# Loading the experts of a batch by kind, with one semaphore for each kind

## The diff under test

The two expert numbers are loaded into registers first. The two transfers of expA are issued one after the other, then the two of expB. Each kind has its own semaphore. `middle` waits for the expA transfers alone, `experts_out` for those of expB, and VectorE's `gate` of the next batch for both.

```diff
-        experts_landed, stored = sem("experts_landed"), sem("stored")
+        experts_A_landed, experts_B_landed, stored = sem("experts_A_landed"), sem("experts_B_landed"), sem("stored")
...
-                for n in range(2):
-                    e = eng.value_load(topi[0:1, n:n + 1], min_val=0, max_val=E - 1)
+                chosen = [eng.value_load(topi[0:1, n:n + 1], min_val=0, max_val=E - 1) for n in range(2)]
+                for n, e in enumerate(chosen):
                     eng.dma_start(ya[:, :, n * R:(n + 1) * R],
                                   expA[bass.ds(e, 1), :, :].rearrange("o p (c r) -> (o p) c r", r=R)
-                                  ).then_inc(experts_landed, 16)
+                                  ).then_inc(experts_A_landed, 16)
+                for n, e in enumerate(chosen):
                     eng.dma_start(yb[n * R:(n + 1) * R, :],
                                   expB[bass.ds(e, 1), :, :].rearrange("o p n -> (o p) n")
-                                  ).then_inc(experts_landed, 16)
+                                  ).then_inc(experts_B_landed, 16)
...
             def middle(b):
-                go.wait_ge(experts_landed, 64 * (b + 1))
+                go.wait_ge(experts_A_landed, 32 * (b + 1))
...
             def experts_out(b):
                 go.wait_ge(mid_scaled, b + 1)
+                go.wait_ge(experts_B_landed, 32 * (b + 1))
...
             def gate(b):
...
                 if b:
-                    go.wait_ge(experts_landed, 64 * b)
+                    go.wait_ge(experts_A_landed, 32 * b)
+                    go.wait_ge(experts_B_landed, 32 * b)
```

## What the kernel has to compute

```python
def reference(x, ctx_1024, ...):
    x = x + xattn(layernorm(x), ctx_1024)      # softmax(h @ ctx.T) @ ctx
    x = x + attn(layernorm(x), Wq_down, Wk_down, Wv_down, ...)   # causal, 16 heads
    x = x + ffn(layernorm(x), Wr, A, Bw)
    return x

def ffn(x, Wr, A, Bw):
    gates = _gates(x[:, 0, :], Wr)              # top 2 of 8, softmax over the two
    mid = jnp.einsum('blh,erh->belr', x, A)     # A: (8, 64, 512)
    expert_out = jnp.einsum('belr,ehr->belh', mid, Bw)   # Bw: (8, 512, 64)
    weighted = jnp.einsum('be,belh->blh', gates, expert_out)
    return x + weighted
```

## The kernel as it stood

| | |
|---|---|
| median of 3 runs | 831.65 us (827.7 to 833.45) |
| the profiled execution, and its span | 827.07 us, 825.0 us |
| TensorE matmul / VectorE / ScalarE / GpSimd busy | 93% / 83% / 64% / 35% |
| chain that ended last | PE 67%, DVE 18%, ACT 4%, DMA 4%, issue 3%, SyncE's queue 2% |
| expA transfers | 32 of 128 KB, 2.8 us median from issue to landing |
| expB transfers | 32 of 128 KB, 3.2 us median from issue to landing |

### One profiled run, no edit

How to read it: one execution, slowest core, us unless ns; L and a number is a source line. 1 busy time by engine, 2 the same in 40 slices (tenths; PEclk the granted TensorE clock), 3 DMA queues, 4 the chain that set the end, 5 groups by cost and what they waited for, 6 DMA issues and landing times.

```text
span 825.0 us, 13940 instructions
## 1 busy us (share of the span) xinstructions
PE 765.9 (93%) x4760; PEld 627.5 (76%) x4760; DVE 685.6 (83%) x1775; ACT 524.0 (64%) x959; POOL 288.4 (35%) x182
## 2 busy tenths in 40 slices
PE   8999898999999999999989899998999899898975
PEld 7988786878778787877868787886878687686754
DVE  4668988989888888989899898999989897988662
ACT  4665947757584866759385766758585775747240
POOL 1113333353425245442434434343334435132210
PEclk9999999999999999999999999999999999999998
DMA  8996656765667566556657556565656645554011
GB/s 303 312 321 243 203 178 196 224 200 177 191 217 222 187 206 215 188 171 216 192 193 236 197 193 192 191 203 192 229 188 211 218 152 190 175 166 171 1 39 39
DMA packets 63446, 159.67 MB, mean 194 GB/s; under 512 B 22288, under 2 KB 22544, under 8 KB 63376
## 3 DMA queue, kind: packets, MB, share of 16 engines
q1 hardware_dynamic: 62944, 158.36, 57.5%
q10 hardware_dynamic: 432, 0.43, 0.1%
HBM read 154.57 MB, written 4.19 MB: 192 GB/s over the span
## 4 chain that ended last, share of the span: by engine, by line
PE 67%; DVE 18%; ACT 4%; DMA 4%; issue 3%; SPq 2%; POOL 0%; DVEq 0%; ACTq 0%
PE bank_self L304 6%; PE bank_self L306 6%; PE bank_self L305 6%; PE bank_scores L334 6%; PE bank_scores L331 6%; PE bank_scores L332 6%; PE bank_cross_out L357 5%; DVE ctx_low L647 5%; PE bank_cross_out L360 5%; PE bank_cross_out L358 5%; DVE bank_self L755 4%; PE bank_transposed L297 3%; PE bank_self L297 3%; PE bank_scores L297 3%; DMA ctx_raw<-ctxN 2%
## 5 line engine op out<-in xcount | busy, mean ns | idle before, releaser
L502 ACT ACTIVATE ctx_high<-ctx_raw 128x1024 fp32r<-128x1024 f32 x256 | 269.0, 1072 | 101.5 <-PE bank_scores L334 66.9
L866 POOL TENSOR_TENSOR ctx_low<-ctx_raw,ctx_high 128x1024 fp32r<-128x1024 f32 x64 | 172.0, 2688 | 322.8 <-ACT ctx_high L502 322.8
L647 DVE TENSOR_TENSOR ctx_low<-ctx_raw,ctx_high 128x1024 fp32r<-128x1024 f32 x192 | 248.6, 1303 | 13.4 <-ACT ctx_high L502 13.0
L357 PE MATMUL bank_cross_out<-ctx_high,cross_probT_high 128*128 128x512 f32 x256 | 110.4, 431 | 11.6 <-DVE cross_probT_low L689 11.6
L331 PE MATMUL bank_scores<-ctx_high,cross_qT_high 128*128 128x512 f32 x256 | 107.1, 418 | 0.4 <-DVE cross_qT_low L664 0.4
L360 PE MATMUL bank_cross_out<-ctx_low,cross_probT_high 128*128 128x512 f32 x256 | 101.9, 398 | 1.0 <-DVE ctx_low L647 1.0
L358 PE MATMUL bank_cross_out<-ctx_high,cross_probT_low 128*128 128x512 f32 x256 | 100.9, 394 | 0.0
L334 PE MATMUL bank_scores<-ctx_low,cross_qT_high 128*128 128x512 f32 x256 | 100.2, 391 | 0.0
L332 PE MATMUL bank_scores<-ctx_high,cross_qT_low 128*128 128x512 f32 x256 | 99.9, 390 | 0.0
L304 PE MATMUL bank_self<-wqkv_high,tokensT_high 128*128 128x512 f32 x192 | 76.2, 397 | 0.5 <-DVE tokensT_low L725 0.5
L584 ACT ACTIVATE self_scores<-bank_self,self_max 128x128 f32<-128x128 f32 x256 | 73.5, 401 | 3.4 <-DVE self_max L755 3.4
(11 more groups left out here) (129 smaller groups left out, 1513.4 us busy)
## 6 DMA issues: line engine op xcount, KB each, us to landing
ctx_raw<-ctxT SPq DMA_DIRECT2D x128, 512.0 KB, 4.1
ctx_raw<-ctxN SPq DMA_DIRECT2D x128, 512.0 KB, 4.5
ctx_raw<-wdT SPq DMA_DIRECT2D x12, 512.0 KB, 5.6
x_in<-x SPq DMA_DIRECT2D x16, 256.0 KB, 2.7
expert_A<-expA SPq DMA_DIRECT2D x32, 128.0 KB, 2.8
expert_B<-expB SPq DMA_DIRECT2D x32, 128.0 KB, 3.2
out<-x_normed_third SPq DMA_DIRECT2D x16, 256.0 KB, 2.3
ctx_raw<-wc SPq DMA_DIRECT2D x2, 512.0 KB, 5.1
```

Of the source, the lines that this page charges most:

```text
L357: eng.matmul(bank_o[:, :], ph, vh, start=g == 0 and tile == 0, stop=False)
L502: eng.activation(hi[:, n % SPLIT, :], raw[:, slot, :], ACT.Copy).then_inc(ctx_high, 1)
L647: eng.tensor_tensor(lo[:, n % SPLIT, :], raw[:, C_PLACE[n] % RAW, :], f32(hi[:, n % SPLIT, :]), ALU.subtract).then_inc(low_dve, 1)
L866: eng.tensor_tensor(lo[:, n % SPLIT, :], raw[:, C_PLACE[n] % RAW, :], f32(hi[:, n % SPLIT, :]), ALU.subtract).then_inc(low_pool, 1)
```

## Timing with the edit

Change in run time: -0.64%.

| | before | after |
|---|---|---|
| median of 20 runs | 833.4 us (827.7 to 836.96) | 827.46 us (823.75 to 832.22) |
| ratio, 95% interval | | 0.9936 (0.9914 to 0.9958) |
| the profiled execution, and its span | 827.07 us, 825.0 us | 829.6 us, 827.5 us |
| mean granted TensorE clock of that execution | 0.989 | 0.984 |
| chain that ended last | PE 67%, DVE 18%, DMA 4% | PE 63%, DVE 20%, DMA 6% |

The change makes the kernel 0.64% faster, 0.42% to 0.86%: on 831.65 us that is 5.3 us, 3.5 to 7.2. The executions of one kernel differ by 8.5 to 9.3 us, more than the gain, and the two that were profiled happen to stand the other way round (825.0 and 827.5 us). So the two spans can't be compared as they are; single steps of a batch can.

What follows compares the result with a forecast made beforehand. TensorE was taken as the limit, busy for 93% of the span. Gains of 2.3 us in the body and 0.64 us in the tail, about 3 us, were counted as 2 us: 829.5 us, range 826.3 to 832.8 us.

Steps and rivals of the forecast that it cites:

- the time lies in few batches and the rest cover the transfers: First expert product: TensorE idles for transfers in three body batches and the tail; elsewhere scores and projections cover them.
- all the body's wait should go: First expert product, all batches but the last: TensorE's 2.3 us wait for transfers vanishes, its longest being 1.1 us.
- the tail gives 0.64 us: Last batch: the first expert product starts only 0.64 us earlier, as TensorE is busy with filler transposes until 818.37.
- the new order makes the first matrices land 1.4 us sooner: Expert transfers: second expA issued some 0.7 us sooner, landing at 817.6 in the last batch; the wait ends 1.4 us earlier.
- part of the 3 us would be taken up by waits for VectorE: Whole kernel: waits for VectorE absorb part of the gain, so about 3 us is counted as 2 us.
- the context pieces behind the expert transfers leave at about the same time: SyncE's queue: it issues the same four transfers, so the context pieces behind them leave at about the same time.
- The start of the sum: Time before the change from which the gain was subtracted: 831.65 us.
- no new wait comes of the second matrices: Last batch: the second expB lands near 819.0, at latest 819.4, ahead of its use at 820.04.
- The rival: Register loads before the first transfer, and VectorE waits growing about 0.2 us in each of 16 batches: 834.5 us.

## Afterwards

### Why the prediction was right in direction and range, and small in its size

The main cause of the outcome: before the change TensorE started the first expert product only when all four transfers had landed, and in four of 16 batches (0, 11, 12 and 15) the last of them, a second matrix that this product doesn't read, landed after everything else was ready. With a wait for the first matrices alone, the product started 0.97, 0.57, 1.24 and 1.13 us sooner, counted from the gate's product (the short matmul that scores the experts), in those batches, 3.9 us in all. The kernel went from 833.4 to 827.46 us in 20 runs each, ratio 0.9936 (0.9914 to 0.9958), or 3.5 to 7.2 us; run again the ratio was 0.9954 (0.9926 to 0.9982), 1.5 to 6.2 us. The 3.9 us lie in both intervals, but they come from one execution of each kernel; other executions put the same step at 1.6 to 3.3 us. With the order of the issues changed but one semaphore kept, the kernel took 832.4 us, ratio 1.0009 (0.9975 to 1.0043), and adding the second semaphore took it to 826.37 us in runs made together. With this early start (the first product waits for the first matrices alone) kept in the four batches only it took 826.0 us, ratio 0.9918 (0.9882 to 0.9955).

The prediction was 829.5 us, some 2 us of gain, in a range of 826.3 to 832.8 us; the measured 827.46 us lies in it, but the ratio makes the gain 5.3 us where 2 us were forecast. Within 1% was given 0.93, and 0.64% is within 1%. Point by point:

- That the time lies in few batches and the rest cover the transfers. Right: batches 1 to 10 have 8.40 to 8.52 us from the gate's product to the first expert product in every kernel, with either wait.
- That all the body's wait should go, 2.3 us, TensorE's own idle time at that step. The mechanism was right and the term too small: measured from gate to product it was 0.97 + 0.57 + 1.24 = 2.8 us. The idle times read for the same three batches were 0.80, 0.41 and 1.08 us, each 0.16 or 0.17 us less than the gain in distance. The ends of matmuls are modelled in the profile; the distance between two starts doesn't depend on them. In two other kernels that wait for all four transfers in these batches the same three sum to 1.8 and 1.2 us, so the term varies from one execution to the next.
- That the tail gives 0.64 us, held by the filler transposes. The holder was right. The size is no constant: the 32 transposes took 6.30 us before, 5.25 us after and 6.60 us when the changed kernel was run again, and the tail gave 1.13 us in one run and 0.50 us in the other. Behind the short filler the product waited 0.56 us for a first matrix.
- That the new order makes the first matrices land 1.4 us sooner and that the wait ends as much sooner. Only the tail shows the landing, as the product still waits for a first matrix there: the wait ended 1.13 us sooner, not 1.4. In the body the order was not needed: with the semaphores alone and the old order, batches 0, 11 and 12 had 7.48, 7.05 and 6.56 us, the same as with the whole change. Whether the order gains anything in the tail no run shows, as that kernel's filler was slow and no wait was left behind it.
- That part of the 3 us would be taken up by waits for VectorE, so that 2 us count. No row stood behind the size. The kind is borne out in part: with the product 1.24 us sooner in batch 12, TensorE then waited 0.71 us for VectorE, and the stretch from this gate's product to the next went only from 45.19 to 44.60 us. In four other executions with the early start in this batch it came to 43.9 us, so the whole gain passed on. In batch 13 the second product waited 1.45 us for VectorE, which waited for ScalarE and a late context piece; a wait of 1.1 to 1.8 us is there in all four kernels with the early start in every batch, and 0.3 to 0.6 us in the others; its cause isn't shown. As a forecast of the measured gain the discount was wrong: the rows gave 2.3 + 0.64 = 2.9 us, it made them 2, and the ratio gave 5.3.
- That the context pieces behind the expert transfers leave at about the same time. Right: in batch 13 they leave 4.87 us after the gate's product before and 4.81 us after it with the change. The one that mattered landed later all the same.
- The start of the sum: 831.65 us was the median of three runs, and that of 20 runs was 833.4 us. From 833.4 us the same 2 us would have given 831.4 us, 3.9 us above the measured time; the low start brought the forecast to 2.0 us above it. That is luck.
- That no new wait comes of the second matrices. Nearly right: one of 0.75 us, in batch 12, where the first product now runs so early that the second catches up with its transfer. It cost 0.26 us, since the second product waits for VectorE in the other executions: it started 8.39 us after the gate's product with this wait and 8.13 us in the change run again. So it is not what made the stretch of batch 12 0.7 us longer than elsewhere; the wait for VectorE behind it is most of that.
- The rival, both register loads ahead of the first transfer and small waits that grow, 834.5 us: the kernel with the new order alone has those loads first and took 832.4 us against 830.99 us before, its interval around 1. The first half of the rival, the loads, is thus not seen; the second half, small waits for VectorE in every batch, is seen in single batches only.

A transfer of 128 KB took 2.8 to 3.2 us from issue to landing here. The Trainium skill, DMA: Bandwidth & Descriptors, section on the anatomy of one DMA, gives about 2.0 us of fixed cost and the bytes at 436 GB/s for transfers issued from GpSimd, an estimate of 2.3 us for 128 KB; these were issued from SyncE, and the trace, which is longer by 0.5 to 0.9 us, decides. The Trainium skill, DMA: Bandwidth & Descriptors, section Rules for kernel authors, says to issue early, compute, and wait on the semaphore late; the trace agrees: with the wait for the second matrices moved to their own product, TensorE met it in one batch of 16.

What stays open is the size. The two comparisons of the changed kernel gave 5.3 and 3.8 us, the semaphores alone 2.4 us, and the kernel that takes its first matrices from the batch before (and so computes with the wrong ones) 2.9 us. The steps in the traces give 1.6 to 3.9 us, less what batch 13 loses and what batch 14 loses, where the product starts 0.6 us later in the five kernels with the early start in that batch, at a granted clock of 0.85 to 0.92 in place of 1.00. The intervals allow them to be the same, but no trace shows where 5.3 us would come from. The kernel with the early start in the other twelve batches had 0.9974 (0.9943 to 1.0005), so a small share from them isn't excluded by time, though no product starts sooner in batches 1 to 10.

### What to carry to other kernels

When several transfers share one semaphore, look at which of them the waiting instruction reads: the gain of splitting the wait is the distance between the start of the step and that of a fixed step before it, batch by batch, not an average. Reordering issues without splitting the wait moved nothing here, since the last one stays last. Follow a step that starts sooner as far as the next gate, in more than one execution: what it gained may be lost to a wait behind it in one and pass on in another. Get the time before from enough runs when the gain is smaller than their spread.

### What the runs showed of the hardware that was not expected

One kernel's executions spread by 8.4 to 11.1 us, and dips of TensorE's granted clock are part of it: batch 5 took 46.6 us at 1.00, batches 2 and 3 took 47.8 and 48.05 us at 0.96, and there were three such batches, at 0.96 or 0.97, in the execution before and four in the one after. The mean clock of an execution doesn't order the times, though: in the first comparison the changed kernel took 823.75 us at 0.985 and 829.6 us at 0.984.

The filler at the end runs at a clock that is not the same from run to run. The granted clock of the last batch's filler, before and after the change (the first figure behind the counts):

```profile
811.65:818.40 6.75, 6.72 (x34) 6.48 (x34) 0.97 (x7) 0.20 (x1) 0.00 (x0) 0.57 0.31 80
```

```profile
815.30:821.00 5.70, 5.65 (x34) 5.41 (x34) 0.97 (x7) 0.20 (x1) 0.00 (x0) 0.68 0.26 62
```

0.57 and 0.68 are mixes of the two levels, 1.2 and 2.4 GHz, after TensorE had been idle 3.12 and 3.13 us ahead of the turned third tile and 1.25 and 1.24 us ahead of the gate's product. The same 32 transposes differ by 1.05 us through it (6.30 and 5.25 us), as much as the change gains in that batch.
